# Output projection of two cross attentions: one float32 matmul per head, or three rounded passes with operands split on three engines

### What is the reference?

```python
def _L0_xattn_ref(latents, context, Wq, Wk, Wv, Wo):
    b, q_len, _ = latents.shape
    kv_len = q_len + context.shape[1]
    hidden_states = jnp.concatenate([context, latents], axis=1)
    q = (latents @ Wq).reshape(b, q_len, N_KV_HEADS, N_GROUPS, HEAD_DIM)
    k = (hidden_states @ Wk).reshape(b, kv_len, N_KV_HEADS, HEAD_DIM)
    v = (hidden_states @ Wv).reshape(b, kv_len, N_KV_HEADS, HEAD_DIM)
    scores = jnp.einsum('bqhgd,bkhd->bhgqk', q, k) * scale
    attn = jax.nn.softmax(scores.astype(jnp.float32), axis=-1).astype(q.dtype)
    out = jnp.einsum('bhgqk,bkhd->bqhgd', attn, v)
    return out.reshape(b, q_len, N_HEADS * HEAD_DIM) @ Wo
...
def _L1_xattn_ref(query, kv, Wq, bq, Wkv, bkv, Wo, bo):
    q = (query @ Wq + bq).reshape(B, L, NKV, G, HDIM)
    k_, v_ = jnp.split(kv @ Wkv + bkv, 2, axis=-1)
...
    scores = jnp.einsum('blkgd,bmkd->bkglm', q, k) * scale
    attn = jax.nn.softmax(scores, axis=-1)
    o = jnp.einsum('bkglm,bmkd->blkgd', attn, v).reshape(B, L, NHEAD * HDIM)
    return o @ Wo + bo
...
x = x + _L0_xattn_ref(_layernorm(x), ctx_4096, ...)
...
x = x + _L1_xattn_ref(_layernorm(x), ctx_4096, ...)
...
```

### Which lines change?

A rounded value `hi` and the rest `lo` replace each float32 operand of the product with `Wo`, and hi·hi, hi·lo and lo·hi are accumulated in three rounded passes. The weights are split in steps 4, 6, 8 and 10 of each group (WS): ScalarE copies to `wo_hi`, GpSimd subtracts to `wo_lo`. The heads are split in step 0 of the next group (HSPLIT): ScalarE copies to `heads_hi`, in the second cross attention with the bias that VectorE added before, and VectorE subtracts to `heads_lo`. The split heads lie where `diag` and `diag_sum` lie, the split weights in room behind the values, which the next stage uses for its own weights, so two waits there move. Lines in parentheses name the engine.

```diff
             if i in (4, 6, 8, 10):
+                plan += [("WS", g, i // 2 - 2)]
...
+            if g and i == 0:
+                plan += [("HSPLIT", g - 1)]
             if g and i == 1:
                 plan += [("WOA", g - 1, 0), ("WO", g - 1, 1)]
...
-            plan += [("WOA", g, 0)] + [("WO", g, j) for j in (1, 2, 3)] + [("XADD",)]
+            plan += [("HSPLIT", g), ("WOA", g, 0)] + [("WO", g, j) for j in (1, 2, 3)] + [("XADD",)]
...
+        wo_hi = place("wo_hi", [P, 4, D], F32R)
+        wo_lo = place("wo_lo", [P, 4, D], F32R)
...
+        heads_hi = place("heads_hi", [P, 4, TOK], F32R, at=pt_base)
+        heads_lo = place("heads_lo", [P, 4, TOK], F32R, at=pt_base + 2048)
...
-                        load(self.Wo[n * P:(n + 1) * P, :], "wo_part", t.at("wo_part") + 1)
...
+                        load(self.Wo[n * P:(n + 1) * P, :], "wo_lo", t.at("wo_lo") + 1)
...
 (TensorE, WOA and WO)
-                            if self.layer == 0:
-                                pe.wait_ge(self.sem("scaled"), t.at("scaled"))
-                            else:
-                                pe.wait_ge(self.sem("heads_out"), t.local("OUT"))
-                        w = ring_item(t, 0)
-                        pe.matmul(self.x_bank, heads[:, j, :], w, start=(j == 0), stop=(j == 3)
-                                  ).then_inc(self.sem("wo_part"), 1)
+                            pe.wait_ge(self.sem("h_lo"), t.at("h_lo"))
+                            pe.wait_ge(self.sem("wo_lo"), t.at("wo_lo"))
+                        three_passes(pe, self.x_bank, [(heads_hi[:, j, :], heads_lo[:, j, :],
+                                                        wo_hi[:, j, :], wo_lo[:, j, :])], start=(j == 0), stop=(j == 3)
+                                     ).then_inc(self.sem("wo_part"), 1)
...
 (ScalarE)
+                    elif kind == "WS":
+                        weights, landed = self.item(t)
+                        act.wait_ge(*landed)
+                        if e[1]:
+                            act.wait_ge(self.sem("wo_part"), t.at("wo_part"))
+                        nc.scalar.activation(wo_hi[:, e[2], :], weights, ACT.Copy).then_inc(self.sem("wo_hi"), 1)
+                    elif kind == "HSPLIT":
+                        if e[1]:
+                            act.wait_ge(self.sem("wo_part"), t.at("wo_part"))
+                        if self.layer == 0:
+                            act.wait_ge(self.sem("scaled"), t.at("scaled"))
+                            nc.scalar.activation(heads_hi[:], heads[:], ACT.Copy).then_inc(self.sem("h_hi"), 1)
+                        else:
+                            kv = e[1] // self.per_kv
+                            act.wait_ge(self.sem("scaled"), t.at("scaled"))
+                            nc.scalar.activation(heads_hi[:], heads[:], ACT.Identity, bias=bias_v[:, kv:kv + 1]
+                                                 ).then_inc(self.sem("h_hi"), 1)
...
 (VectorE)
-                        if self.layer == 1:
-                            kv = g // self.per_kv
-                            dve.wait_ge(self.sem("scaled"), t.at("scaled") + 1)
-                            ins = nc.vector.tensor_scalar(dst, dst, bias_v[:, kv:kv + 1], None, ALU.add)
-                            ins.then_inc(self.sem("heads_out"), 1)
+                    elif kind == "HSPLIT":
+                        dve.wait_ge(self.sem("h_hi"), t.at("h_hi") + 1)
+                        if self.layer == 0:
+                            minus(heads_lo[:], heads[:], heads_hi[:]).then_inc(self.sem("h_lo"), 1)
+                        else:
+                            kv = e[1] // self.per_kv
+                            nc.vector.scalar_tensor_tensor(heads_lo[:], heads[:], bias_v[:, kv:kv + 1],
+                                                           heads_hi[:].bitcast(F32), ALU.add, ALU.subtract
+                                                           ).then_inc(self.sem("h_lo"), 1)
...
 (GpSimd)
-                    if e[0] == "SUM":
+                    if e[0] == "WS":
+                        pool.wait_ge(self.sem("wo_hi"), t.at("wo_hi") + 1)
+                        nc.gpsimd.tensor_tensor(wo_lo[:, e[2], :], self.item(t)[0], wo_hi[:, e[2], :].bitcast(F32),
+                                                ALU.subtract).then_inc(self.sem("wo_lo"), 1)
+                    elif e[0] == "SUM":
...
 (after the first cross attention)
+                if h == 8:
+                    sp.wait_ge(cross[0].sem("wo_part"), attended["wo_part"])
...
-            pool.wait_ge(cross[0].sem("pv"), attended["pv"])
+            pool.wait_ge(cross[0].sem("wo_part"), attended["wo_part"])
             nc.gpsimd.memset(flat(m_cpad[:]), 0.0).then_inc(sem("m_cpad_clear"), 1)
```

More of the change, by code:

```diff
@@ L165, in attention_plan @@
                 evictions += out
+            if i in (4, 6, 8, 10):
+                plan += [("WS", g, i // 2 - 2)]
             if g and i == 2:
@@ L222 @@
     "OUT": {"scaled": 1},
+    "WS": {"wo_hi": 1, "wo_lo": 1},
+    "HSPLIT": {"h_hi": 1, "h_lo": 1},
     "WOA": {"work": 1, "wo_part": 1},
@@ L226 @@
 }
-ITEMS = {"WK": 1, "WV": 2, "QA": 4, "WOA": 1, "WO": 1}
+ITEMS = {"WK": 1, "WV": 2, "QA": 4, "WS": 1}
 STEPS = {
@@ L598, in visit @@
                             load(self.Wq[c * P:(c + 1) * P, n * 512:(n + 1) * 512], "q_part", t.at("q_part") + 3)
-                    elif e[0] in ("WOA", "WO"):
+                    elif e[0] == "WS":
                         g, j = e[1:]
-                        if (g, j) == (GROUPS - 1, 0):
-                            if L == 0:
-                                mla_first_loads(sp)
-                            else:
-                                sp.wait_ge(self.sem("k_full"), t.at("k_full"))
-                                sp.wait_ge(self.sem("v_full"), t.at("v_full"))
-                                ssm_first_loads(sp)
                         n = 4 * g + j
-                        load(self.Wo[n * P:(n + 1) * P, :], "wo_part", t.at("wo_part") + 1)
-                        if L == 0 and n == NHEAD - 1:
+                        load(self.Wo[n * P:(n + 1) * P, :], "wo_lo", t.at("wo_lo") + 1)
+                    elif e[:2] == ("HSPLIT", GROUPS - 1):
+                        if L == 0:
+                            mla_first_loads(sp)
                             mla_second_loads(sp)
+                        else:
+                            sp.wait_ge(self.sem("k_full"), t.at("k_full"))
+                            sp.wait_ge(self.sem("v_full"), t.at("v_full"))
+                            ssm_first_loads(sp)
                 self.walk(visit)
@@ L796, in visit @@
                         if e[1]:
-                            act.wait_ge(self.sem("wo_part"), t.at("wo_part"))
+                            act.wait_ge(self.sem("h_lo"), t.at("h_lo"))
                         nc.scalar.activation(flat(heads[:]), banks[:, OUT_BANKS[e[1] % 2], :], ACT.Copy
@@ L879, in visit @@
                             dve.wait_ge(self.sem("m_row"), t.at("m_row"))
+                            dve.wait_ge(self.sem("wo_part"), t.at("wo_part"))
                         nc.vector.tensor_tensor(diag[:], per_head(ident, 4, P), per_column(stat[:, 0:4], 4, P),
```

### Where does the old version spend its time?

How to read it: one execution, slowest core, us unless ns; L and a number is a source line. 1 busy time by engine, 2 the same in 40 slices (tenths; PEclk the granted TensorE clock), 3 DMA queues, 4 the chain that set the end, 5 groups by cost and what they waited for, 6 DMA issues and landing times.

```text
span 1325.1 us, 17036 instructions
## 1 busy us (share of the span) xinstructions
PE 1223.4 (92%) x5928; PEld 884.2 (67%) x5928; DVE 716.4 (54%) x1325; ACT 615.5 (46%) x1248; POOL 461.0 (35%) x378
## 2 busy tenths in 40 slices
PE   5799999999998797888999999999999688999996
PEld 4676667776663465577778768767775277877872
DVE  3347676346675253234453564465356267777782
ACT  3335554435554144224443343353434147877861
POOL 0015553335555400001423333153334414556560
PEclk9999999999999799999999999999998789999997
DMA  7011022021014336011020210112017077888810
GB/s 252 13 32 41 31 64 88 0 65 56 16 32 138 126 124 228 29 63 40 2 87 9 64 57 32 40 40 81 9 32 262 7 246 241 289 300 302 289 63 8
DMA packets 73232, 129.20 MB, mean 98 GB/s; under 512 B 6696, under 2 KB 17195, under 8 KB 72892
## 3 DMA queue, kind: packets, MB, share of 16 engines
q1 hardware_dynamic: 73148, 128.11, 29.1%
HBM read 127.77 MB, written 0.33 MB: 97 GB/s over the span
## 4 chain that ended last, share of the span: by engine, by line
PE 85%; DVE 6%; ACT 4%; issue 2%; POOL 2%; DMA 0%; POOLq 0%; SPq 0%; DVEq 0%; ACTq 0%
PE banks L701 15%; PE banks L474 12%; PE banks L475 12%; PE banks L476 12%; PE banks L726 5%; PE banks L641 4%; PE banks L1477 4%; PE banks L1537 3%; PE banks L1000 2%; PE banks L1517 2%; POOL total L937 2%; PE banks L690 1%; PE banks L716 1%; ACT scores L793 1%; PE banks L1502 1%
## 5 line engine op out<-in xcount | busy, mean ns | idle before, releaser
L937 POOL TENSOR_TENSOR total<-total,scores 128x512 f32<-128x512 f32 x248 | 321.3, 1295 | 298.3 <-ACT scores L793 286.1
L869 DVE TENSOR_TENSOR top<-top,banks 128x512 f32<-128x512 f32 x248 | 170.3, 686 | 268.3 <-ACT scores L788 266.4
L788 ACT ACTIVATE scores<-banks 128x512 f32<-128x512 f32 x264 | 157.2, 596 | 284.2 <-PE banks L476 283.3
L701 PE MATMUL banks<-scores,values 128*128 128x512 f32 x528 | 266.3, 594 | 1.3 <-ACT scores L793 1.2
L793 ACT ACTIVATE scores<-scores 128x512 f32<-128x512 f32 x264 | 165.2, 629 | 108.3 <-DVE scores L888 107.4
L474 PE MATMUL banks<-q_hi,k_hi 128*128 128x512 f32 x264 | 166.8, 632 | 19.0 <-DVE top L869 10.9
L888 DVE TENSOR_TENSOR scores<-scores,banks 128x512 f32<-128x512 f32 x264 | 177.0, 679 | 5.8 <-PE banks L690 5.1
L701 PEld LDWEIGHTS banks<-scores,values 128*128 128x128 f32 x528 | 99.1, 189 | 40.8 <-issue 11.4
L474 PE MATMUL banks<-wv_hi,ctx_hi 128*128 128x256 f32 x392 | 123.4, 315 | 0.0
L1714 POOL TENSOR_TENSOR gate_lo<-s_w,gate_hi 128x512 fp32r<-128x512 f32 x64 | 93.3, 1488 | 68.0 <-ACT gate_hi L1657 68.0
L476 PE MATMUL banks<-wv_hi,ctx_lo 128*128 128x256 f32 x392 | 110.7, 283 | 0.0
(11 more groups left out here) (266 smaller groups left out, 1985.1 us busy)
## 6 DMA issues: line engine op xcount, KB each, us to landing
s_w<-s_in SPq DMA_DIRECT2D x36, 1024.0 KB, 5.3
ring<-Wq SPq DMA_DIRECT2D x64, 256.0 KB, 3.7
ring<-Wo SPq DMA_DIRECT2D x64, 256.0 KB, 3.3
s_w<-s_out SPq DMA_DIRECT2D x16, 1024.0 KB, 5.5
m_wo<-m_wo SPq DMA_DIRECT2D x32, 256.0 KB, 3.0
s_acum<-acum_rows SPq DMA_DIRECT2D x16, 512.0 KB, 6.0
e_w<-e_w SPq DMA_DIRECT2D x6, 1024.0 KB, 8.8
scores<-ctxT SPq DMA_DIRECT2D x4, 1024.0 KB, 11.6
```

What stands on the lines that cost most here:

```text
L701: pe.matmul(banks[:, OUT_BANKS[g % 2], :], values[:, tile, kv * P:(kv + 1) * P], scores[:, u % SLOTS, :], start=(tile == 0), stop=(tile == ...
L788: nc.scalar.activation(scores[:, u % SLOTS, :], banks[:, u % SCORE_BANKS, :], ACT.Copy).then_inc(self.sem("s_kept"), 1)
L869: ins = nc.vector.tensor_tensor(top[:], top[:], s, ALU.max)
L937: ins = nc.gpsimd.tensor_tensor(total[:], total[:], s, ALU.add)
```

### How fast was the old version?

| what | value |
|---|---|
| time, median of 3 runs | 1327.26 us (1326.84 to 1329.18) |
| time of the profiled execution, and its span | 1326.89 us, 1325.1 us |
| busy share of the span: TensorE, VectorE, ScalarE, GpSimd | 92%, 54%, 46%, 35% |
| mean granted TensorE clock, as a share of full speed | 0.965 |
| chain that ended last, by engine | PE 85%, DVE 6%, ACT 4%, POOL 2%, issue 2% |
| 130 to 405 us, inside the first cross attention: PE busy, POOL busy, granted clock | 272.72 of 275 us, 126.67 us, 1.00 |
| 405 to 441 us, its last group: PE busy, POOL busy, granted clock | 26.22 of 36 us, 25.99 us, 0.84 |
| 441 to 448 us, its last four `Wo` matmuls: granted clock, their time | 0.60, 6.09 us |
| SUB on VectorE, 128x512 (L888): mean | 0.679 us |
| bias on VectorE, 128x512 (L911): mean | 0.486 us |
| SUM on GpSimd, 128x512 (L937): mean | 1.295 us |
| run of 13 SUMs at the end of the second cross attention | 18.20 us |

### What happened to the run time?

Slower: a run takes 1.4% more time than it did.

The changed kernel takes 1347.34 us (median of 4 runs, 1346.78 to 1347.80) against 1328.17 us before: 1.0145 times the time, with a 95% interval of 1.0127 to 1.0162, so about 19 us slower. The forecast was 1341 us, in a range of 1331 to 1351 us.

The account below looks back on a forecast made before the run. The prediction took TensorE to bound the two cross attentions, and GpSimd's sums their last groups. Its terms, -7 + 2.5 + 13 + 6, gave about +14 us and so 1341 us, with a range of 1331 to 1351 us.

Parts of the forecast that it names:

- The shorter passes: At about nine boundaries inside a layer, where key matmuls cover the heads' split: 0.75 us less per group, -7 us.
- The projection's wait for the split heads: At the other boundaries inside a layer: projection waits for copy and subtraction, about 0.6 us more than saved, +2 to +3 us.
- Four subtractions inside the run of sums that ends each attention: Last group of each cross attention: about 6 us on GpSimd's path plus 0.6 us for the first copy, +13 us together.
- The stall through the score slots: First cross attention's four groups without key matmuls: GpSimd can't catch up, scores stall perhaps 1 to 2 us each, +6 us.
- the heads' split and the faster passes: At the layer ends: splitting the heads (1.3 us) and faster passes at the low clock about cancel.

### Why was the prediction right, and which term was too small?

The main cause of the slower time is that GpSimd, which already sums the exponentials, was given the weights' subtractions in stretches where it had no time for them. Added alone to the kernel before, the splitting of weights (a copy on ScalarE and a subtraction on GpSimd, four times per group) gave 1.0155 times the time (1.0140 to 1.0170), as much as the whole change (1.0145); with the subtractions cut to 32 of 512 columns in all groups but the first of each attention, and all else of the change kept, 1331.75 us were left of 1347.34 us. In the items below, groups are the 8 groups of heads of each cross attention, a boundary is where one group gives way to the next, and losses are differences of a group's length, taken from OUT (the scaling of a group's output) to the next OUT, in the profiles.

- **The shorter passes** were put at -7 us, 0.75 us at each of nine boundaries at which key matmuls (which compute the next keys on TensorE) cover the split of the heads. The size is about right at five of them: -0.61 to -0.67 us apiece at four, and -2.45 us at the last of them, at the end of the second attention, of which 1.8 us is TensorE's clock (see the last section). At the other four the next value weights are split as well, and the gain is nil: VectorE's split of those weights (`wv_lo`) does not end sooner than before, and the matmuls that use it now wait for it. At the first boundary of the second attention the first of them starts 8.53 us after OUT before the change (671.86 to 680.39 us) and 8.59 us after it (688.53 to 697.12 us), now with TensorE idle ahead of it. Before:

```profile
677.38 2.86 DVE L806 TENSOR_TENSOR wv_lo<-ring,wv_hi 128x512 fp32r<-128x512 f32 x2
...
680.39 0.35 PE L474 MATMUL banks<-wv_hi,ctx_hi 128*128 128x256 f32 x1
```

  After:

```profile
694.09 2.88 DVE L830 TENSOR_TENSOR wv_lo<-ring,wv_hi 128x512 fp32r<-128x512 f32 x2
...
697.12 0.36 PE L484 MATMUL banks<-wv_hi,ctx_hi 128*128 128x256 f32 x1 [0.48 <-DVE wv_lo L830]
```

  All nine together gave -5.1 us, 1.8 us of it by the clock.
- **The projection's wait for the split heads**, where nothing covers it, was put at +2 to +3 us over the five remaining boundaries. Three of them lead into groups of the first attention that have no key matmuls; these lost 0.8, 0.8 and 1.0 us more than the one such group that has no projection either. The other two lead into the last groups, which lost 0.8 and 0.1 us more than with the splitting of weights alone. Together +3.5 us, slightly above the forecast. The timeline of VectorE at one of the three, in the changed kernel:

```profile
177.78 0.69 DVE L931 TENSOR_TENSOR heads<-heads,banks 128x512 f32<-128x512 f32 x1 [0.17 <-PE banks L725]
...
179.23 0.69 DVE L830 TENSOR_TENSOR heads_lo<-heads,heads_hi 128x512 fp32r<-128x512 f32 x1 [0.16 <-ACT heads_hi L812]
...
183.04 0.69 DVE L948 TENSOR_TENSOR x<-x,banks 128x512 f32<-128x512 f32 x1 [1.92 <-PE banks L486]
```

  The heads are scaled at 178.47 us and split at 179.92 us: 1.45 us later, and the passes give 0.7 us of it back. (0.3 us of the third's 1.0 us goes with TensorE's clock and not with the wait: it was at 0.59 from 415 to 423 us, and at 0.79 in the run with the last groups' subtractions on VectorE, where this group, with the same code, lost 0.3 us less.)
- **Four subtractions inside the run of sums that ends each attention** were put at +13 us, with the ScalarE copy ahead of the first. Added alone they cost 4.71 and 4.79 us, together 9.5 us; with the wait for the heads, of the item before, the two groups lost 5.52 and 4.87 us. The mechanism is right: with these subtractions on VectorE the two groups lost 1.17 and 0.97 us. The size was about a quarter too large. In the first attention's last group three subtractions stand inside the run of 14 sums and lengthen it from 19.62 to 22.7 us, 1.03 us each where 1.3 to 1.5 us were allowed: a subtraction takes 1.28 us but runs right behind a sum, whereas two dependent sums have a gap of about 0.13 us between them.
- **The stall through the score slots** in four groups without key matmuls (scores are copied to a ring of 17 slots, and the copy to a slot waits for the sum that last read it) was put at 1 to 2 us each, 6 us in all. This is the term that was too small: 2.44 us in the group without any projection, 2.42 to 2.57 us in all four with the splitting added alone, so 9.8 us. The step was right: two sums and a subtraction take 3.9 us on GpSimd, two steps 3.1 us on TensorE, and after the first subtraction each one costs the full difference of 0.8 us, three times. With one more slot the loss fell by 1.4 us in three of the groups, about one step; in the fourth it fell by 3.3 us, but there the clock differed too.

In the two profiles the terms give -5.1 + 3.5 + 9.5 + 9.8 = +17.7 us, where the forecast added up -7 + 2.5 + 13 + 6. The passes, the wait and the stall came out 1.9, 1.0 and 3.8 us higher and the last groups 3.5 us lower; these misses partly cancel, and that the sum of the terms is off by only about 3 us is in part luck. At the two layer ends, where the forecast had the heads' split and the faster passes cancel, the time from the last OUT to the addition to `x` went from 6.92 to 7.28 us and from 7.04 to 6.76 us. The remaining 3.3 us lie almost all behind the second attention's last OUT (+3.1 us), but for that projection in code that the change does not touch: the kernel with 18 slots, which has the same instructions there, differs from before by +0.2 us. TensorE's granted clock there was 0.96 before and 0.87 after in the 40 us that begin 40 us into that stage. That the clock is the cause is likely but not shown; the two profiled executions are 20.9 us apart and the medians 19.2 us, so the medians may hold only part of it.

The Trainium skill, page "GPSIMD Engine Reference", section 3.1, puts a two-input elementwise operation on GpSimd at about twice VectorE's time (4497 against 2293 ns at 2048 elements). This trace agrees: 1.286 us for the weights' subtraction on GpSimd, 0.69 us for the heads' on VectorE, same shape.

### What carries over to other kernels?

An engine with a low busy share over the whole run (here GpSimd, 35%) can still be the one that bounds a stretch: before giving it work, compare its time per step with the bottleneck's in each stretch (1.40 against 1.55 us here), and look at what a ring of buffers makes wait for it. Place the work by stage: in the groups with key matmuls these subtractions cost nothing that shows, in the last group they stood on the path. Shortening a group's projection by 0.7 us pays only where nothing else ends that stretch.

### What was not expected of the hardware?

VectorE's subtraction of two tiles in SBUF is slowed by GpSimd beside it, its work on a tile in PSUM is not. In the changed kernel the 12 subtractions for the value weights are all 128x512: the four with GpSimd idle took 0.69 us, the eight beside its sums 1.19 to 1.77 us. In the run with the last group's subtractions on VectorE these took 1.34 us, the subtractions of the maximum (one operand in PSUM) 0.68 us next to them. GpSimd pays as well: there the second sum of each pair took 1.54 us instead of 1.27 us. The Trainium skill, page "GPSIMD Engine Reference", section 1, says that GpSimd's way to SBUF is shared with VectorE, with contention for VectorE instructions with two SBUF inputs; this trace agrees.

At the last boundary of the second attention TensorE's clock fell in the kernel before and not in the changed one. Before, 1012 to 1020 us, and after, 1024 to 1032 us (per stretch: us, busy us of each engine, granted clock, DMA share, GB/s):

```profile
1012.00:1016.00 4.00, 3.39 (x14) 2.33 (x15) 2.17 (x4) 0.00 (x0) 0.00 (x0) 0.65 1.05 388
1016.00:1020.00 4.00, 4.00 (x6) 1.46 (x5) 2.67 (x5) 0.81 (x2) 0.61 (x1) 0.50 1.04 387
```

```profile
1024.00:1028.00 4.00, 2.50 (x17) 1.81 (x15) 2.02 (x3) 1.36 (x3) 0.00 (x0) 1.00 1.04 388
1028.00:1032.00 4.00, 2.72 (x7) 0.92 (x7) 3.34 (x7) 0.96 (x2) 0.59 (x1) 1.00 1.04 387
```

Both had TensorE idle for 1.5 us, up to 1012.0 us before and up to 1026.7 us after. From there to OUT it took 5.96 us before and 4.18 us after, and these 1.8 us are the clock's part. All four kernels with the three passes show -2.45 us for that group; the splitting alone shows +0.01 us. The lower level is 1.2 GHz, the upper 2.4 GHz. In the stage behind the second attention it is the other way round, 0.96 granted before (1096 to 1136 us) and 0.87 after (1114 to 1154 us):

```profile
1096.50:1136.50 40.00, 35.62 (x229) 30.33 (x230) 29.75 (x60) 34.89 (x84) 20.44 (x15) 0.96 0.79 266
```

```profile
1114.00:1154.00 40.00, 35.06 (x211) 30.03 (x211) 27.50 (x58) 31.71 (x76) 17.14 (x13) 0.87 0.71 245
```

What decides it is left open; no run was made for it. Differences of 2 to 3 us around such points should not be put down to the code.
